# The edge pass of a four-network graph kernel: bfloat16 parts for two products, gathers written out, loads and adds in another order

## The chip, the cores and the metric

The kernel runs on one core of a Trainium2 chip. The metric is the device time of one execution in microseconds (us), as the median of several runs.

## What is computed

A graph of 3,125 nodes (128 features each) and 103,125 edges, sorted by destination, goes through four small graph networks, each with a residual and a layer norm behind it. The third network computes a message for every edge and sums the messages by destination; the per-edge time features that the fourth network needs are computed in the same pass over the edges. Cut to what matters here:

```python
def _L2_gnn_ref(x, node_attr, edge_src, edge_dst, edge_sh, edge_scalars, ...):
    sc0 = x0 @ W_sc0 * inv * a
    y0 = x0 @ W_l1_0 * inv * a
    y1 = jnp.einsum('nuc,uv->nvc', x1, W_l1_1) * inv * a[:, :, None]
    h = jax.nn.silu(edge_scalars @ W_fc1 / np.sqrt(10.0))      # 10 -> 100
    w = h @ W_fc2 / np.sqrt(100.0)                             # 100 -> 128
    x0e = y0[edge_src]
    x1e = y1[edge_src]
    m00 = w00 * x0e * sh0
    m11 = w11 * jnp.einsum('euc,ec->eu', x1e, sh1) / SQ3
    m01 = w01[:, :, None] * x0e[:, :, None] * sh1[:, None, :]
    m10 = w10[:, :, None] * x1e * sh0[:, :, None]
    sums = jax.ops.segment_sum(edge_feat, edge_dst, num_segments=n)
...
def _L3_gnn_ref(...):
    tw = edge_time[:, None] @ ta_w1 + ta_b1
    tw = jax.nn.relu(layer_norm(tw, ta_ln_w, ta_ln_b))
    tw = jnp.clip(jnp.tanh(tw @ ta_w2 + ta_b2), -3.0, 3.0)
...
x = _layernorm(x + _L0_gnn_ref(...))
x = _layernorm(x + _L1_gnn_ref(...))
x = _layernorm(x + _L2_gnn_ref(...))
x = _layernorm(x + _L3_gnn_ref(...))
```

## The kernel before

**Stages.** From the start of the span: a setup (to 130 us); a counting stage (130 to 850 us), in which TensorE builds a matrix of edge counts from one-hot tiles that VectorE makes; the first two networks as dense products with that matrix (851 to 1,562 us); the **edge pass** of the third network (1,617 to about 2,990 us); the dense end of the third network; and the fourth network with its gathers and its two weighted passes (to the end).

**Tiles and groups.** The edges are cut into 832 items of 128 edges, each belonging to one block of 128 destination nodes (a bucket). Four items are a group (`GROUP`), four groups (`QUADS`) a turn of 16 items (`RING`), so there are 52 turns and 208 groups. A group whose four items lie in one bucket has `quad_row` > 0, its features lie in one piece, and its four products accumulate in one PSUM place. A group that crosses from one bucket into the next is called mixed here: it takes the `Else` branches, item by item.

**The edge pass.** Each engine has its own program of steps, and `group_step` runs, in step k, each part on the group k minus its lag. On TensorE the parts of a step are, in this order: `hidden` (L867, group k: 10 features to 100 hidden values, 512 columns), `tw_first` (L911, group k: the first layer of the time features), `edge_w` (L876, group k-1: four matmuls, 100 to 128), `tw_second` (L918, group k-1), `by_dest` (L893, group k-3: four one-hot products, 256 columns each) and `tw_third` (L929, group k-2: four matmuls of 8 columns). All of them are float32. VectorE's parts are `tw_copy` (L1657, group k-3), `tw_relu` (L1649, group k), `messages` (L1606 to L1625, group k-2), `add_up` (L1631, or L1638 four times for a mixed group, group k-4) and `heads` (L1488, the one-hot rows of group k, and every second group L1452, which copies the row numbers of eight items into `idx_ring`). ScalarE does `silu` (L1160), `copy_w` (L1172, L1176) and `tanh` (L1182). GpSimd gathers the source rows of each item with an indirect DMA (L525), in a loop that waits for `idx_ring`.

**SyncE's queue.** `edge_turn` issues, for each group k: the time features of the group (L430, into one of two slots), once `tw_first` of group k-2 is done (`tw1`); then the edge features of the group (`features`, L434, four transfers of 5 KB, into one of four slots), once `hidden` of group k-4 is done. `hid_ps` counts the finished `hidden` products and starts at 4, so `hold(sp, S("hid_ps"), k + 1)` is a wait for `hidden` of group k-4. `hold` waits and then increments a semaphore that nothing reads.

**Waits between the engines.** `tw_first(k)` waits for its slot to be loaded (`tw_in0` or `tw_in1`) and for `tw_copy` of group k-3; `tw_relu(k)` waits for `tw_first(k)`; `by_dest` waits for the messages of its group. All parts of an engine run in the order in which they are written:

```python
parts = [(hidden, 0), (lambda i, k, g: tw_first(i, k, g, True), 0), (edge_w, 1), (tw_second, 1), (by_dest, 3),
         (tw_third, 2)]
```

## Time and profile before

| | |
|---|---|
| runs (3) | 5849.28, 5854.93, 5856.33 us, median 5854.93 |
| the profiled execution | 5843.95 us, of which the span is 5842.1 us |
| busy, share of the span | PE 67%, PEld 51%, DVE 54%, ACT 18%, POOL 46% |
| mean granted clock of TensorE | 0.785 of full speed |
| 1700 to 2300 us (inside the edge pass) | PE busy 569.66 of 600 us, DVE 408.92, ACT 214.36, POOL 363.15; granted clock 0.96; DMA engines 18% busy |
| chain that ended last | PE 44%, POOL 28%, issue 15%, DVE 5% |

The span runs from the first to the last instruction of one profiled execution. The chain that ended last is followed back from the last instruction: at each step to what released it, or to the instruction before it on its engine. A granted clock of 1.00 is 2.4 GHz, one of 0.50 is 1.2 GHz.

### The profile page before, as it was taken

What the parts mean: (1) busy time and instruction counts of PE and PEld (TensorE: products, weight loads), DVE (VectorE), ACT (ScalarE), POOL (GpSimd) and SP (SyncE); (2) the same over time, 40 slices, a digit from 0 to 9 for tenths busy, and PEclk for the clock granted to TensorE, in tenths of its full rate; (3) what the DMA queues carried; (4) which work ended last, traced back from release to release, by engine and by line L of the source; (5) the groups of instructions that cost most, each with busy time, mean ns of one, the idle gap of its engine ahead of it and who ended that gap; (6) DMA issues with size and microseconds to landing.
All of it is one profiled execution on the core that took longest, in us unless ns stands there. A gap on an engine that the chain in (4) does not pass through costs nothing.

```text
span 5842.1 us, 104832 instructions
## 1 busy us (share of the span) xinstructions
PE 3937.8 (67%) x26357; PEld 2998.3 (51%) x26358; DVE 3182.8 (54%) x7105; ACT 1046.0 (18%) x1928; POOL 2714.6 (46%) x2691
## 2 busy tenths in 40 slices
PE   0777769999889999999978561046665652066665
PEld 0666654555456666666755551035554551055554
DVE  4878871111166666666752895234444794344444
ACT  0334440001033333333321220000000220000001
POOL 2000000000056666665620677777772577777771
PEclk9999989999899999999987665556666665566656
DMA  3000000000111111111100555266773454456772
GB/s 52 23 0 0 0 0 1 12 1 1 47 43 46 46 46 46 47 47 46 48 23 26 106 108 165 58 173 173 192 195 93 92 107 113 126 156 189 194 190 60
DMA packets 514128, 451.25 MB, mean 77 GB/s; under 512 B 164803, under 2 KB 420291, under 8 KB 511334
## 3 DMA queue, kind: packets, MB, share of 16 engines
q0 software_dynamic: 86864, 172.48, 13.2%
q1 hardware_dynamic: 347958, 139.70, 9.3%
q10 hardware_dynamic: 79200, 137.73, 7.7%
q8 instruction: 56, 0.92, 0.1%
q14 instruction: 50, 0.41, 0.0%
HBM read 312.33 MB, written 137.31 MB: 77 GB/s over the span
## 4 chain that ended last, share of the span: by engine, by line
PE 44%; POOL 28%; issue 15%; DVE 5%; DMA 2%; ACT 2%; DVEq 2%; POOLq 0%; SPq 0%; ACTq 0%; PEldq 0%
POOL mem L525 25%; PE ps L729 8%; PE ps L719 7%; PE ps L893 6%; PE ps L911 3%; PE ps L876 3%; PE ps L867 3%; PE ps L918 3%; PE ps L929 2%; POOL gat L525 2%; PE ps L613 2%; PE ps L636 1%; PE ps L642 1%; DVE rings L1412 1%; PE ps L648 1%
## 5 line engine op out<-in xcount | busy, mean ns | idle before, releaser
L525 POOL DMA_INDIRECT mem<-tab,srcI x1616 | 1643.6, 1017 | 850.8 <-issue 488.0
L525 POOL DMA_INDIRECT rings<-tab,idx_ring x832 | 843.2, 1013 | 576.1 <-DVE idx_ring L1452 340.8
L687 PE MATMUL ps<-rings 128*128 128x128 f32 x3328 | 778.4, 407 | 442.5 <-DVE rings L1503 382.3
L687 PEld LDWEIGHTS ps<-rings 128*128 128x128 f32 x3328 | 667.5, 298 | 553.4 <-issue 553.3
L1488 DVE TENSOR_TENSOR rings<-iota,dloc 128x512 f32<-128x512 f32 x624 | 430.6, 691 | 659.3 <-PE ps L687 648.5
L525 POOL DMA_INDIRECT mem<-in_ea_rows,item_i x7 | 6.6, 944 | 1435.8 <-DVEq L1573 1434.0
L719 PE MATMUL ps<-rings,mem 128*128 128x128 bf16 x7488 | 498.0, 230 | 210.2 <-DVE rings L1412 145.5
L719 PEld LDWEIGHTS ps<-rings,mem 128*128 128x128 bf16 x7488 | 459.6, 103 | 248.6 <-DVE rings L1412 178.5
L1410 DVE TENSOR_SCALAR mem<-mem 128x1152 bf16<-128x1152 f16 x832 | 430.4, 517 | 132.7 <-PE ps L719 126.4
L729 PE MATMUL ps<-mem 128*128 128x512 fp8e4 (+1 forms) x2450 | 484.2, 360 | 24.7 <-ACT mem L1107 13.1
L893 PE MATMUL ps<-mem,rings 128*128 128x256 f32 x1664 | 399.0, 383 | 2.5 <-DVE mem L1631 2.5
L893 PEld LDWEIGHTS ps<-mem,rings 128*128 128x128 f32 x1664 | 321.7, 193 | 142.9 <-issue 109.3
L729 PEld LDWEIGHTS ps<-mem 128*128 128x128 bf16 x2450 | 227.3, 99 | 277.0 <-issue 23.2
L1050 ACT ACTIVATE mem<-mem 128x512 f32<-128x512 f32 (+1 forms) x63 | 35.1, 580 | 1770.1 <-DVE mem L1520 1770.1
L1649 DVE TENSOR_SCALAR mem<-ps 128x512 f32<-128x512 f32 x208 | 143.9, 692 | 343.9 <-PE ps L911 343.9
L655 PE MATMUL ps<-weights,small 128*4 128x128 f32 (+1 forms) x7 | 2.6, 373 | 468.6 <-DVE small L1696 468.6
L982 PE MATMUL ps<-mem 128*128 128x100 bf16 x3276 | 269.4, 274 | 69.5 <-DVE mem L1734 69.5
L1503 DVE TENSOR_TENSOR rings<-rings,mem 128x512 f32<-128x512 f32 x416 | 288.0, 693 | 34.4 <-DMA rings<-rows_d 33.9
L982 PEld LDWEIGHTS ps<-mem 128*128 128x128 bf16 x3276 | 255.4, 138 | 86.2 <-issue 65.3
L876 PEld LDWEIGHTS ps<-weights,mem 100*128 100x128 f32 x1664 | 234.5, 204 | 107.5 <-issue 107.5
L911 PE MATMUL ps<-mem 128*128 128x512 f32 x416 | 229.8, 636 | 62.5 <-DVE mem L1657 60.3
L1172 ACT ACTIVATE mem<-ps,mem 128x64 f32<-128x64 f32 x832 | 193.5, 315 | 389.3 <-PE ps L876 368.1
(306 smaller groups left out, 5693.2 us busy)
## 6 DMA issues: line engine op xcount, KB each, us to landing
...
mem<-in_ea10T SPq DMA_DIRECT2D x832, 5.0 KB
rings<-tab,idx_ring POOLq DMA_INDIRECT x832
...
```

Of the source, the lines that this page charges most:

```text
L525: pool.indirect_dma_start(dst, None, table, bass.IndirectOffsetOnAxis(index, 0)).then_inc(S(sem), 16)
L687: return pe.matmul(ps[:, bass.ds(place, P)], hot[:, u * P:(u + 1) * P], rows[:, u * P:(u + 1) * P], start=False, stop=False, skip_group_ch ...
L719: last = pe.matmul(packed_sum[:, k * P:(k + 1) * P], src_hot[:, c * CW + k * P:c * CW + (k + 1) * P], dst_hot[:, c * P:(c + 1) * P], start ...
L729: pe.matmul(ps[:, a:b], parts16[part][:, k * P:(k + 1) * P], counts[:, k, a:b], start=(part == 0 and k == 0), stop=False, skip_group_check ...
L876: last = pe.matmul(ps[:, 512 + j * P:512 + (j + 1) * P], hid_ring[:, ((g % 2) * GROUP + j) * P:((g % 2) * GROUP + j + 1) * P], w["wfc2"][0 ...
L893: last = pe.matmul(ps[:, o:o + 256], hot[:, u * P:(u + 1) * P], msg_ring[:, m:m + 256], start=(j == 0 or not together), stop=(j == GROUP - ...
L911: pe.matmul(tw1_ps, taln, tw_ring[:, g % 2 * TW_COLS:(g % 2 + 1) * TW_COLS], start=True, stop=True).then_inc(S("tw1"), 1)
L982: last = pe.matmul(z_candidates(j, j + 1), zhotT[:, (s * ZR + j) * P:(s * ZR + j + 1) * P], ztab[:, part * 100:(part + 1) * 100], start=(p ...
L1172: nc.scalar.activation(dst[:, 0:2 * MUL], src[:, 0:2 * MUL], ACT.Copy, scale=shT[:, bass.ds(k * (4 * GROUP) + 4 * j, 1)])
L1410: vec.tensor_scalar(src_hot[:, c * CW:(c + 1) * CW], node_iota16, src_col[:, bass.ds(i * RING + u, 1)], None, ALU.is_equal)
L1488: return vec.tensor_tensor(cut(hot[:, g * GROUP * P:(g + 1) * GROUP * P], P), iota[:].unsqueeze(1).to_broadcast([P, GROUP, P]), wide(dloc[ ...
L1503: vec.tensor_tensor(cut(group, C), cut(group, C), wide(pT[:, bass.ds(k * (4 * GROUP), 4 * GROUP)], C), ALU.mult).then_inc(S("item_ready"), 1)
```

## The change

**Bfloat16 parts.** The edge features, the time features and the two weight matrices that meet them are split into three bfloat16 parts each (`split`: a cast, a subtraction, a cast, a subtraction, on GpSimd). The weights are split in the setup. The features are split in 52 rounds of 128x208 numbers: SyncE loads a piece (`split_load`), GpSimd splits it, SyncE stores three parts to DRAM, and GpSimd starts a round once the stores of the round before have landed. These rounds stand behind `alt_flag` on both engines, which waits for the end of the counting stage, and on SyncE ahead of the loads for the second network. `hidden` becomes one bfloat16 product over 90 rows (3 parts of the weights by 3 parts of the features), `tw_first` one over 27 rows. The clearing of the two rings and a copy of the weights on VectorE go.

**Feature loads.** `feature_step` loads the features of a group as one transfer of 90 rows (four of them for a mixed group). Four groups are loaded ahead of the pass, and in `edge_turn` the step for group k+4 stands ahead of the load of the time features of group k.

**Gathers.** GpSimd's 832 gathers of the edge pass are written out, each with its fixed column of `srcI`, and wait on `msg` (the messages of four groups back) in place of `idx_ring`; L1452 goes.

**Adds.** `messages_and_sums` reads `quad_row` ahead of the messages. For a group with one bucket the add follows the messages as before; for a mixed group the four adds stand between the instructions of `messages`.

Cut to its core:

```diff
+LEAD = 4
+SPLIT = 208
+EA_SPLITS = 10 * EW // P // SPLIT
+TW_SPLITS = 3 * EW // P // SPLIT
+assert EA_SPLITS * SPLIT * P == 10 * EW and TW_SPLITS * SPLIT * P == 3 * EW
...
-        wfc1 = sb("wfc1", [P, 100])
+        hid_w = sb("hid_w", [90, 100], BF16)
+        tw1_w = sb("tw1_w", [27, P], BF16)
...
+        ea16_d = dram("ea16_d", [30, EW], BF16)
+        tw16_d = dram("tw16_d", [9, EW], BF16)
+        hid_w_d = dram("hid_w_d", [3, 10, 100], BF16)
+        tw1_w_d = dram("tw1_w_d", [3, 3, P], BF16)
...
-        tw_ring = G[3][:, 2 * TW_COLS:4 * TW_COLS]
+        tw_ring = G[3][0:27, 2 * TW_COLS:3 * TW_COLS].bitcast(BF16)
...
-        ea_ring = big[:, 6 * SLOT:6 * SLOT + RING * P]
+        ea_ring = big[0:90, 6 * SLOT:6 * SLOT + RING * P // 2].bitcast(BF16)
...
+            def split_load(n):
+
+                source, c = (io["ea10T"], n) if n < EA_SPLITS else (tw_d, n - EA_SPLITS)
+                flat = source.rearrange("r e -> (r e)").rearrange("(n p j) -> n p j", p=P, j=SPLIT)
+                sp.dma_start(split_in[n % 2], flat[c]).then_inc(S(f"split_in{n % 2}"), 16)
+
+            sp.wait_ge(S("tw_out"), 48)
+            for q in range(3):
+                sp.wait_ge(S("split"), 4 * 2)
+                sp.dma_start(hid_w_d[q], split16[q][0:10, 0:100]).then_inc(S("split_out"), 16)
+                sp.dma_start(tw1_w_d[q], tw1_parts[q]).then_inc(S("split_out"), 16)
+            sp.wait_ge(S("split_out"), 16 * 6)
+            for p in range(3):
+                load(hid_w[30 * p:30 * p + 30, :], hid_w_d.rearrange("q k c -> k q c"), "split_w_in")
+                load(tw1_w[9 * p:9 * p + 9, :], tw1_w_d.rearrange("q k c -> k q c"), "split_w_in")
+            split_load(0)
+            split_load(1)
...
+            for n in range(EA_SPLITS + TW_SPLITS):
+                sp.wait_ge(S("split"), 4 * (n + 3))
+                target, c, rows_in = (ea16_d, n, 10) if n < EA_SPLITS else (tw16_d, n - EA_SPLITS, 3)
+                for part in range(3):
+                    flat = target[part * rows_in:(part + 1) * rows_in].rearrange("r e -> (r e)").rearrange(
+                        "(n p j) -> n p j", p=P, j=SPLIT)
+                    sp.dma_start(flat[c], split16[part]).then_inc(S("split_out"), 16)
+                if n + 2 < EA_SPLITS + TW_SPLITS:
+                    split_load(n + 2)
+
...
-            sp.wait_ge(S("tw_out"), 48)
+            sp.wait_ge(S("split_out"), 16 * 3 * (EA_SPLITS + TW_SPLITS + 2))
             sp.wait_ge(S("scaled"), 1)
 
-            def edge_turn(i):
+            def feature_step(i, g):
+
+                def features(u, n, at):
+                    sp.dma_start(ea_ring[:, u * P:(u + n) * P], ea16_d[:, bass.ds(at, n * P)].unsqueeze(1)
+                                 .to_broadcast([30, 3, n * P])).then_inc(S(f"load_in{g}"), 16)
+
+                first = sp.value_load(quad_tile[0:1, bass.ds(i * QUADS + g, 1)], min_val=0, max_val=TILES)
+                with sp.If(first > 0):
+
+                    hold(sp, S("hid_ps"), i * QUADS + (g + 1))
+                    features(g * GROUP, GROUP, first * P)
+                    sp.sem_inc(S(f"load_in{g}"), 16 * (GROUP - 1))
+                with sp.Else():
+                    hold(sp, S("hid_ps"), i * QUADS + (g + 1))
+                    for j in range(GROUP):
+                        t = sp.value_load(tile_row[0:1, bass.ds(i * RING + g * GROUP + j, 1)], min_val=0,
+                                          max_val=TILES - 1)
+                        features(g * GROUP + j, 1, t * P + P)
+
+            def edge_turn(i, last=False):
                 for g in range(QUADS):
+                    if g + LEAD < QUADS:
+                        feature_step(i, g + LEAD)
+                    elif not last:
+                        feature_step(i + 1, g + LEAD - QUADS)
                     sp.wait_ge(S("tw1"), i * QUADS + (g + 1))
-                    sp.dma_start(tw_ring[0:3, g % 2 * TW_COLS:(g % 2 + 1) * TW_COLS],
-                                 tw_d[:, bass.ds(i * (QUADS * TW_COLS) + g * TW_COLS, TW_COLS)]).then_inc(S(f"tw_in{g % 2}"), 16)
-
-                    def features(u, columns):
-                        sp.dma_start(ea_ring[0:10, u * P:(u + 1) * P], columns).then_inc(S(f"load_in{g}"), 16)
-
-                    first = sp.value_load(quad_tile[0:1, bass.ds(i * QUADS + g, 1)], min_val=0, max_val=TILES)
-                    with sp.If(first > 0):
-
-                        hold(sp, S("hid_ps"), i * QUADS + (g + 1))
-                        for j in range(GROUP):
-                            features(g * GROUP + j, io["ea10T"][:, bass.ds(first * P + j * P, P)])
-                    with sp.Else():
-                        hold(sp, S("hid_ps"), i * QUADS + (g + 1))
-                        for j in range(GROUP):
-                            t = sp.value_load(tile_row[0:1, bass.ds(i * RING + g * GROUP + j, 1)], min_val=0,
-                                              max_val=TILES - 1)
-                            features(g * GROUP + j, io["ea10T"][:, bass.ds(t * P + P, P)])
+                    sp.dma_start(tw_ring[:, g % 2 * TW_COLS:(g % 2 + 1) * TW_COLS],
+                                 tw16_d[:, bass.ds(i * (QUADS * TW_COLS) + g * TW_COLS, TW_COLS)].unsqueeze(1)
+                                 .to_broadcast([9, 3, TW_COLS])).then_inc(S(f"tw_in{g % 2}"), 16)
...
+            for g in range(LEAD):
+                feature_step(0, g)
             edge_turn(0)
-            with sp.Fori(1, TURNS) as i:
+            with sp.Fori(1, TURNS - 1) as i:
                 edge_turn(i)
                 store_terms(i - 1, i * QUADS + 3)
+            edge_turn(TURNS - 1, last=True)
+            store_terms(TURNS - 2, STEPS - QUADS + 3)
...
+            def split(x, parts):
+
+                def then(ins):
+                    splits[0] += 1
+                    ins.then_inc(S("split"), 1)
+                    pool.wait_ge(S("split"), splits[0])
+
+                then(pool.tensor_copy(parts[0], x))
+                then(pool.tensor_tensor(x, x, parts[0], ALU.subtract))
+                then(pool.tensor_copy(parts[1], x))
+                then(pool.tensor_tensor(parts[2], x, parts[1], ALU.subtract))
...
+            for n in range(EA_SPLITS + TW_SPLITS):
+                pool.wait_ge(S(f"split_in{n % 2}"), 16 * (n // 2 + 1))
+
+                pool.wait_ge(S("split_out"), 16 * 3 * (n + 2))
+                split(split_in[n % 2], split16)
...
-            gather_pass(0, tabs[0])
+            for u in range(ITEMS_RUN):
+                k = u // GROUP
+                if u % GROUP == 0 and k >= QUADS:
+
+                    pool.wait_ge(S("msg"), k - QUADS + 3)
+                gather(rows[:, u % RING * P:(u % RING + 1) * P], tabs[0], srcI[:, u:u + 1], f"row_in{k % QUADS}")
...
-                pe.matmul(ps[0:100, 0:512], wfc1[:],
+                pe.matmul(ps[0:100, 0:512], hid_w[:],
                           ea_ring[:, g * GROUP * P:(g + 1) * GROUP * P], start=True, stop=True).then_inc(S("hid_ps"), 1)
...
-                pe.matmul(tw1_ps, taln, tw_ring[:, g % 2 * TW_COLS:(g % 2 + 1) * TW_COLS], start=True,
+                pe.matmul(tw1_ps, tw1_w[:], tw_ring[:, g % 2 * TW_COLS:(g % 2 + 1) * TW_COLS], start=True,
...
-            link(vec.tensor_copy(taln, taln_kept))
...
-            vec.memset(ea_ring, 0.0)
-            vec.memset(tw_ring, 0.0)
...
+            def add_together(k, g, one_bucket):
+                dve.wait_ge(S("sums_ps"), k + 3)
+
+                dve.wait_ge(S("summed"), k * GROUP + 2 * GROUP)
+                dst, o = sums_from_1[:, bass.ds(one_bucket * 256, 256)], sums_at(g, 0)
+                vec.tensor_tensor(dst, dst, ps[:, o:o + 256], ALU.add).then_inc(S("summed"), GROUP)
+
+            def add_tile(k, g, j):
+                b = dve.value_load(bk_row[0:1, bass.ds(k * GROUP + j, 1)], min_val=0, max_val=BUCKETS - 1)
+                dst, o = sums[:, bass.ds(b * 256, 256)], sums_at(g, j)
+                dve.wait_ge(S("sums_ps"), k + 3)
+                dve.wait_ge(S("summed"), k * GROUP + (j + 2 * GROUP))
+                vec.tensor_tensor(dst, dst, ps[:, o:o + 256], ALU.add).then_inc(S("summed"), 1)
+
...
+            def messages_and_sums(i, k, g):
+                one_bucket = dve.value_load(quad_row[0:1, bass.ds(k - 2, 1)], min_val=0, max_val=BUCKETS)
+                with dve.If(one_bucket > 0):
+                    messages(i, k, g)
+                    add_together(k - 2, g, one_bucket)
+                with dve.Else():
+                    messages(i, k, g, between=lambda j: add_tile(k - 2, g, j))
...
-                if g % 2 == 0:
-                    indices(i, g * GROUP)
...
+            full = [(tw_copy, 3), (tw_relu, 0), (messages_and_sums, 2), (heads, 0)]
             for g in range(QUADS):
-                group_step(0, g, parts, first=True)
+                group_step(0, g, parts if g < 4 else full, first=True)
             with dve.Fori(1, TURNS) as i:
                 for g in range(QUADS):
-                    group_step(i, g, parts)
+                    group_step(i, g, full)
```

How SyncE's queue issues in the edge pass (a step of the loop), before; `gat` and `mem` are the tables of first tiles that the branch and the addresses are read from:

```order
L430 DMA mem<-tw_d 3x512 [waits tw1]
L436 TENSOR_LOAD gat
L436 ISA x2
L437 COMPARE_AND_BRANCH
L434 ISA [waits hid_ps]
L434 DMA mem<-in_ea10T 10x128
```

In this order a step first loads the time features, then waits for `hid_ps` and loads the edge features (the second, third and fourth transfer follow). The same place after the change, one step:

```order
L476 TENSOR_LOAD gat
L476 ISA x2
L477 COMPARE_AND_BRANCH
L473 ISA [waits hid_ps]
L473 DMA mem<-ea_d 90x1x512
L477 UNCONDITIONAL_BRANCH
...
L482 UNCONDITIONAL_BRANCH
L496 DMA mem<-tw_d 27x1x512 [waits tw1]
```

The load of the time features (L496) has moved behind the wait for `hid_ps` and the feature transfer; the rows left out are the branch of a mixed group, with four register loads and four transfers. TensorE at the same place after the change, the start of a step in the loop (`hid_w` and `tw_w` are the split weights):

```order
L953 ISA [waits load_in0]
L954 MATMUL ps<-mem,hid_w 100x512 [waits silu]
L993 ISA
L995 REGISTER_ALU [waits tw_in0]
L998 MATMUL ps<-mem,tw_w 128x512 [waits tw_copied]
L963 MATMUL ps<-weights,mem 128x128 [waits w_copied,silu]
L963 MATMUL ps<-weights,mem 128x128 x3
L1005 MATMUL ps<-mem,weights 128x512 [waits tw_tanh,tw_relu]
```

Here nothing has moved against the kernel before: `hidden` comes first, and the wait for the time features (`tw_in0`) stands directly behind it.

## Rows read from the trace of the kernel before

**Rows 1.** The chain of waits from 2000 to 2013 us: start us, us, engine, line.

```profile
2006.74 0.79 PE ps L929 x8
2007.53 0.94 PE ps L867 x2
2008.47 0.86 PE ps L911 x2
2009.33 0.89 PE ps L876 x8
2010.22 0.86 PE ps L918 x2
2011.08 1.73 PE ps L893 x8
```

**Rows 2.** All instructions of line L867: duration ns min/median/max, first and last start us.

```profile
L867 PE MATMUL ps<-mem,wfc x416: 592/652/1173, 1617.2 to 2979.9; 128*100 128x512 f32 x139
```

**Rows 3.** Timeline around a mixed group: start us, us, engine, line, [idle before <-releaser].

```profile
1748.31 0.42 DVE L1638 TENSOR_TENSOR mem<-mem,ps 128x256 f32 x1 [0.79 <-PE ps L893]
...
1752.64 2.05 PE L911 MATMUL ps<-mem 128*128 128x512 f32 x2 [3.25 <-DVE mem L1657]
...
1760.68 1.08 PE L867 MATMUL ps<-mem,wfc 128*100 128x512 f32 x2
```

**Rows 4.** All instructions of line L1638, the adds of mixed groups.

```profile
L1638 DVE TENSOR_TENSOR mem<-mem,ps x80: 420/422/423, 1693.3 to 2935.1; 128x256 f32 x80
```

**Rows 5.** The chain of waits from 1236 us: 25 matmuls of 512 columns, 8-bit moving.

```profile
1237.22 5.40 PE ps L729 x25
```

**Rows 6.** Timeline of the edge pass's first groups, SyncE's queue and TensorE.

```profile
1614.05 1.82 SPq L434 DMA_DIRECT2D mem<-in_ea10T  x4
1616.41 0.25 SPq L430 DMA_DIRECT2D mem<-tw_d  x1
...
1622.66 1.74 SPq L434 DMA_DIRECT2D mem<-in_ea10T  x4
...
1624.61 0.26 SPq L430 DMA_DIRECT2D mem<-tw_d  x1
...
1625.64 1.10 PE L867 MATMUL ps<-mem,wfc 128*100 128x512 f32 x2 [0.58 <-DMA mem<-in_ea10T]
```

**Rows 7.** Timeline of SyncE's queue near 2000 us.

```profile
1999.57 4.30 SPq L434 DMA_DIRECT2D mem<-in_ea10T  x4
...
2009.50 0.25 SPq L430 DMA_DIRECT2D mem<-tw_d  x1
```

**Rows 8.** Timeline of TensorE in the counting stage (130 to 850 us), after idle times.

```profile
437.70 1.14 PE L719 MATMUL ps<-rings,mem 128*128 128x128 bf16 x9 [2.51 <-ACT ps L1096]
...
551.14 0.67 PE L719 MATMUL ps<-rings,mem 128*128 128x128 bf16 x9 [2.51 <-ACT ps L1096]
```

**Rows 9.** Timeline of TensorE at 1633 us.

```profile
1633.34 1.10 PE L911 MATMUL ps<-mem 128*128 128x512 f32 x2 [2.17 <-issue]
```

**Rows 10.** Two windows: us, busy us (x) of PE, PEld, DVE, ACT, POOL, PEclk, DMA share, GB/s.

```profile
409.70:413.50 3.80, 3.80 (x41) 3.80 (x42) 2.34 (x7) 3.77 (x4) 0.00 (x0) 0.56 0.00 0
1752.70:1758.00 5.30, 5.30 (x13) 3.23 (x14) 3.18 (x9) 1.19 (x5) 4.08 (x5) 0.50 0.17 44
```

**Rows 11.** Groups by line, GpSimd, 1640 to 2980 us: busy us, mean ns | idle before.

```profile
L525 POOL DMA_INDIRECT rings<-tab,idx_ring x813 | 822.8, 1012 | 518.8 <-DVE idx_ring L1452 289.0 <-issue 229.8
```

**Rows 12.** Timeline of VectorE, first and last instruction of one step.

```profile
2003.30 0.69 DVE L1649 TENSOR_SCALAR mem<-ps 128x512 f32<-128x512 f32 x1 [1.60 <-PE ps L911]
...
2007.65 0.19 DVE L1657 COPY mem<-ps 128x32 f32<-128x32 f32 x1
```

**Rows 13.** Timeline of SyncE's queue from 845 to 1160 us.

```profile
1114.53 0.33 SPq L348 DMA_DIRECT2D mem<-nodevec_d  x1
```

**Rows 14.** Timeline of VectorE at 1157 us.

```profile
1157.23 1.51 DVE L1551 TENSOR_TENSOR mem<-ps,node 128x512 f32<-128x512 f32 x2 [1.49 <-PE ps L814]
```

**Rows 15.** All transfers of tw_d, 3 stores of 416 KB among them.

```profile
DMA to landing us min/median/max: 2.4/3.8/4.3
```

39 lines of the change are left out of this document (26 added, 13 removed).

## Prediction

> **What bounds the kernel now.** I read first the chain of waits over two steps of the edge pass, since the change works there. In steady state it holds TensorE alone [rows 1]: the six parts of a step follow each other with no gap and take 0.94 + 0.86 + 0.89 + 0.86 + 1.73 + 0.79 = 6.07 us. The stage is longer than that: the 208 `hidden` products start from 1617.2 to 2979.9 us [rows 2], so a step takes 1362.7 / 207 = 6.58 us in the mean and the pass 208 x 6.58 = 1369 us. The timeline shows where the rest comes from. In a mixed group VectorE makes its four adds one after the other, TensorE's `tw_first` waits 3.25 us for `tw_copy` behind them, then runs at half clock, and the next `hidden` starts only at 1760.68 us [rows 3]. There are 80 such adds, so 20 mixed groups [rows 4], and 188 others.
>
> **What the change takes from TensorE.** A bfloat16 product of 512 columns should take what the 512-column products of the dense stage take: 25 in 5.40 us, 0.22 us each [rows 5]. `hidden` falls from 0.94 to 0.22 us and `tw_first` from 0.86 to 0.22 us. The work of a step falls from 6.07 to 0.22 + 0.22 + 0.89 + 0.86 + 1.73 + 0.79 = 4.71 us. If nothing else came in, 1.36 us of each step would be saved, and the stalls of the mixed groups as well.
>
> **The wait that comes in.** SyncE now issues the features of group k+4 ahead of the time features of group k. The features of group k+4 go into the slot of group k, so SyncE holds until `hidden(k)` is done. Only then can it load the time features of group k, and TensorE wants these for `tw_first(k)`, its very next instruction after `hidden(k)`. Before, that load was released by `tw_first(k-2)`, some two steps ahead. Behind `tw_first(k)` on TensorE stands everything else of the step, and VectorE's `tw_relu(k)` waits for it. So each step gets an idle time on the path, from the end of `hidden(k)` to the start of `tw_first(k)`:
> - SyncE wakes: the chain has `tw_first` ending at 9.33 [rows 1] and SyncE's next load starts at 9.50 [rows 7], 0.17 us;
> - one feature transfer: four were issued in 1.74 us [rows 6], 0.44 us each;
> - leaving the branch and preparing the next transfer: from 1615.87 to 1616.41, 0.54 us, or from 1624.40 to 1624.61, 0.21 us [rows 6]; I take 0.38;
> - the issue of the time features, 0.26 us [rows 6];
> - from the end of an issue to the product that waits for it: 1624.40 to 1625.64, 1.24 us [rows 6].
>
> Together 2.49 us. The next register load and branch run while TensorE works and cost nothing; that cover is 4 us long. A transfer of 90 rows may take longer to issue and to land than one of 10. Bounds for the idle time: 2.2 us with the shortest rows, and 3.5 us if the landing takes the 2.4 us that is the shortest for `tw_d` as the trace pairs it [rows 15]. I take 2.5, near the rows of the same queue in the same stage. The Trainium skill (DMA: Bandwidth & Descriptors, "Anatomy of one DMA") puts the fixed cost of a transfer at about 2 us; the trace shows 1.50 us from the start of the issue, and with 2 us the pass would be some 100 us longer than my sum.
>
> **The clock.** In the counting stage TensorE idles 2.51 us at each bucket's end. After it the first nine products mostly take 1.14 us, and sometimes 0.67 us [rows 8]; of the 22 such idle times that the timeline lists, 17 are followed by slow products. The granted clock is then 0.56 in the 3.8 us that follow [rows 10], near its lower level (1.2 GHz). After a mixed group's 3.25 us it is 0.50 for 5.3 us [rows 10]. Against it speaks one idle time of 2.17 us, after which `tw_first` ran at 1.10 us for its two products, at the upper level (2.4 GHz) [rows 9]. An idle time of 2.5 us in each step should thus cost the clock in most of them: 3.8 / 2 = 1.9 us, in 17 of 22, is 1.47 us per step. Bounds: nothing and 1.9.
>
> **Mixed groups.** The adds between the message instructions take VectorE's 3.25 us stall off the path. But SyncE's branch of a mixed group issues four transfers with a register load each in 4.30 us [rows 7], after a first register load of between 1.08 - 0.44 = 0.64 and 1.08 us by the same rows (4.30 / 4 and the plain issue), of which I take 0.79. The idle time before `tw_first` becomes 0.17 + 0.79 + 4.30 + 0.38 + 0.26 + 1.24 = 7.14 us, and the clock costs 5.3 / 2 = 2.65 us.
>
> **What lies beside other work.** GpSimd's gathers took (822.8 + 229.8) / 813 = 1.29 us each with their issue gap [rows 11], 5.18 us per group, whether the row numbers come from `idx_ring` or from `srcI`; a step of over 8 us hides them. VectorE's step, from `tw_relu` to the end of `tw_copy`, is 4.54 us [rows 12]; the branch that it now takes ahead of the messages hides under `tw_relu`. L1452 (0.17 us) and the two clearings saved there are worth nothing while TensorE waits for SyncE.
>
> **The splitting rounds.** 52 rounds start at about 851 us, when the flag is set, and SyncE's load of the degrees for the second network now stands behind them. Before it was issued at 1114.53 us [rows 13], and VectorE needs it at 1157 us [rows 14]. No arithmetic on GpSimd is in this trace. A round is four small operations (I estimate 2 us with their waits, from a VectorE add of 256 columns at 0.42 us [rows 3]) and three stores whose landing the next round awaits, 2.4 to 3.8 us [rows 15], with 0.7 us of issues ahead: 5.1 to 6.5 us. Fifty-two of them end between 1116 and 1189 us. I put the cost at nothing, 50 us at most: below about 5.6 us per round the second network does not wait. The Trainium skill (GPSIMD Engine Reference, "Performance versus the Vector engine") gives 4.5 us for an add of 2048 float32 per partition on GpSimd; by that an operation on 208 is an estimated 0.5 us before its fixed part, and the rounds would end near the point where they begin to cost. It changes my sum by no more than the bound above.
>
> **The sum.** Ordinary step: 4.71 + 2.49 + 1.47 = 8.67 us; 188 of them, 1630 us. Mixed: 4.71 + 7.14 + 2.65 = 14.50 us; 20 of them, 290 us. The pass takes 1920 us where it took 1369: 551 us more. The profiled execution took 5843.95 us, so 6395 us; it lies 11 us under the median of the runs, so I forecast **6400 us**. About 0.2% (12 us) is what a measurement of this kernel can tell from no change.
>
> **Rivals.**
> - *The clock holds.* Idle times of 2.5 us leave the upper level as the one of 2.17 us did. Speaks for it that the float32 products are dense; against it the 17 of 22. Ordinary steps 7.20 us, 1354 us, with the mixed ones 1644: 275 us more, about 6120 us (6040 to 6170). Chance 0.21.
> - *The transfers land late.* With 3.5 us of idle time and a lost clock in each step: 4.71 + 3.5 + 1.9 = 10.1 us, 1901 us, mixed 310 us, pass 2211 us, with 0 to 50 us for the rounds: about 6690 us. For it speaks that the feature transfer now has 90 rows of 1 KB and stands directly ahead; against it the DMA engines' 18% load. Chance 0.11.
> - *SyncE's hold is not tight*, and the kernel gets faster. If the time features were issued early, TensorE would no longer wait for SyncE, and the next limit is GpSimd's 5.18 us per group (VectorE's loop through `tw_first` is about 4.54 + 0.22 + 2 x 0.17 = 5.1 us). 208 x 5.18 = 1077 us and some 26 us for the mixed adds: 266 us less, about 5580 us. It decides by the idle time alone: with the clock kept, mixed steps near 12 us, the pass breaks even where 188 x (4.71 + idle) + 240 = 1369, at 1.3 us, and no path through SyncE in the rows is that short. Chance 0.07.
>
> **How the numbers follow.** The forecast's case has 0.60, the next three 0.21, 0.11 and 0.07, and 0.01 is left for a time within 0.2%. The forecast's own range is 6200 to 6550 us. The range that should hold the time 8 times in 10 reaches over the case with a kept clock and takes part of the late one: 6040 to 6650 us. Slower by over 0.2% 0.92, within it 0.01, faster 0.07.
>
> **What would show it.** Right: in the edge pass TensorE's 27-row product has an idle time of 2.2 to 3 us before it in each step, ended by the transfer from the split time features, and the chain of waits goes through that transfer and SyncE; `hidden` takes 0.2 to 0.45 us; the granted clock of the stage falls from 0.96 to 0.6 to 0.8; VectorE and GpSimd are below 60% busy in it; mixed groups have their longest wait at the same product. The dense stages of the first two networks keep their length. Wrong: a step near 5.2 us with GpSimd on the chain, a granted clock that stays above 0.9, or a second network that starts late.

## The result and the profile after

The changed kernel takes 7070.05 us (median of 4 runs, 7063.57 to 7074.78), the kernel before 5853.75 us beside it (5849.28 to 5856.33): a ratio of 1.2078, 95% interval 1.2059 to 1.2097. It is 1216 us slower. The forecast was 6400 us with a range of 6040 to 6650, so 546 us slower: the side and the mechanism are right, the size is less than half of what was measured. The profiled execution has a span of 7072.9 us.

Nearly all of it is in the edge pass (1222 us of the 1231 by which the spans of the two traces differ). All instructions of `hidden` (now L954; its row answers to [rows 2]) and the window of the pass (us, busy us of PE, PEld, DVE, ACT, POOL, granted clock, DMA share, GB/s):

```profile
L954 PE MATMUL ps<-mem,hid_w x208: 397/397/667, 1616.0 to 4200.7; 90*100 90x512 bf16 x104
```

```profile
1620.00:4200.00 2580.00, 1554.63 (x5739) 1122.43 (x5739) 931.85 (x2314) 509.02 (x1442) 876.76 (x822) 0.70 0.12 32
```

The pass starts where it did (1617.2 before) and lasts 4200.7 - 1616.0 = 2584.7 us where it lasted 1362.7: 1222 us more. A step is 12.49 us in the mean, before 6.58. TensorE is busy for 60% of the pass, VectorE and GpSimd for 36% and 34%: no engine is the bound. The page's chain of waits and costliest groups (the whole span; busy, mean ns | idle before, releaser) say who is waited for:

```profile
PE 46%; POOL 17%; issue 13%; DMA 8%; SPq 6%; DVE 5%; ACT 2%; DVEq 1%; ACTq 1%; POOLq 0%; PEldq 0%
...
L580 POOL DMA_INDIRECT rings<-tab,srcI x832 | 887.1, 1066 | 1739.5 <-DVE mem L1711 1514.9
...
L998 PE MATMUL ps<-mem,tw_w 27*128 27x512 bf16 x208 | 123.2, 592 | 1029.0 <-DMA mem<-tw_d 747.6
```

TensorE stands idle 1029 us ahead of the one product `tw_first` (L998), 748 us of it for the load of the time features and 281 us for VectorE's `tw_copy`; GpSimd's gathers now wait 1515 us for VectorE. The timeline of one ordinary step of the changed kernel (start us, us, engine, line, [idle before <-releaser]), the place of [rows 1]:

```profile
3007.02 0.40 PE L954 MATMUL ps<-mem,hid_w 90*100 90x512 bf16 x1
3007.20 0.19 DVE L1758 COPY mem<-ps 128x32 f32<-128x32 f32 x1 [2.74 <-PE ps L1016]
3007.67 0.94 SPq L473 DMA_DIRECT2D mem<-ea_d  x1
3009.15 0.83 SPq L496 DMA_DIRECT2D mem<-tw_d  x1
3011.53 0.60 PE L998 MATMUL ps<-mem,tw_w 27*128 27x512 bf16 x1 [4.11 <-DMA mem<-tw_d]
3012.06 2.08 PE L963 MATMUL ps<-weights,mem 100*128 100x128 f32 x8
...
3013.93 1.91 PE L1005 MATMUL ps<-mem,weights 128*128 128x512 f32 x2
...
3015.64 2.07 PE L980 MATMUL ps<-mem,rings 128*128 128x256 f32 x8
...
3017.54 0.95 PE L1016 MATMUL ps<-attw,mem 128*128 128x8 f32 x8
3018.35 0.40 PE L954 MATMUL ps<-mem,hid_w 90*100 90x512 bf16 x1
```

The loop of the forecast is there link by link: `hidden` ends at 7.42, SyncE issues the features at 7.67 and the time features at 9.15, and TensorE goes on at 11.53. Each link is longer than it was put: 0.25 us to wake, 0.94 for one feature transfer, 0.54 between the two, 0.83 for the time features, 1.55 from the end of that issue to the product, 4.11 in all. Then TensorE runs at half clock, 1.2 GHz: L963 takes 2.08 us and L1005 1.91, where the same lines take 1.16 and 1.02 us in steps without a wait (run 1 below), L980 is back at the upper level after its first products (2.07 us, and 1.89 in a step without a wait), and L1016 is at it. From the start of L998 to the next `hidden` it is 6.82 us here, and 4.70 us in steps without a wait. Every fourth step ends its wait otherwise:

```profile
3020.56 0.83 SPq L496 DMA_DIRECT2D mem<-tw_d  x1
3021.62 0.36 SPq L503 DMA_DIRECT2D ae_d<-mem  x1
3023.29 0.19 DVE L1758 COPY mem<-ps 128x32 f32<-128x32 f32 x1 [6.55 <-DMA ae_d<-mem]
3023.63 0.58 PE L998 MATMUL ps<-mem,tw_w 27*128 27x512 bf16 x1 [4.88 <-DVE mem L1758]
```

The store of the attention terms (L503) is issued behind both loads; `tw_copy` (L1758) may not write the ring before it has landed, and `tw_first` waits for `tw_copy`. A mixed group of the changed kernel, which answers to [rows 3, 7]:

```profile
2952.48 0.40 PE L954 MATMUL ps<-mem,hid_w 90*100 90x512 bf16 x1
...
2953.82 7.56 SPq L473 DMA_DIRECT2D mem<-ea_d  x4
2961.66 0.81 SPq L496 DMA_DIRECT2D mem<-tw_d  x1
2963.97 0.60 PE L998 MATMUL ps<-mem,tw_w 27*128 27x512 bf16 x1 [11.09 <-DMA mem<-tw_d]
```

Four transfers with their register loads now take 7.56 us of SyncE; they took 4.30 [rows 7].

Sorted by their length, the 207 steps of the trace are 187 of 11.80 us in the mean (4.28 us of idle time before L998) and 20 above 15 us, of 18.90 (11.39 idle): 187 x 11.80 + 20 x 18.90 = 2585 us, the whole pass.

### The profile page after: what moved, and what is told of

Read it like the earlier page. It is cut to its first block, busy times and chain, and to the rows that moved or that the text cites. A ratio compares the mean times of both kernels' runs of the same rounds, so it can differ in the third digit from the quotient of the medians.

```text
span 7072.9 us, 102749 instructions
## 1 busy us (share of the span) xinstructions
PE 4185.8 (59%) x25941; PEld 3188.0 (45%) x25942; DVE 3178.5 (45%) x6998; ACT 1063.2 (15%) x1928; POOL 2877.2 (41%) x2908
## 4 chain that ended last, share of the span: by engine, by line
PE 46%; POOL 17%; issue 13%; DMA 8%; SPq 6%; DVE 5%; ACT 2%; DVEq 1%; ACTq 1%; POOLq 0%; PEldq 0%
POOL mem L580 15%; PE ps L816 7%; PE ps L980 7%; PE ps L806 6%; PE ps L963 6%; DMA mem<-tw_d 5%; PE ps L774 5%; PE ps L1005 5%; SPq L473 4%; PE ps L1016 2%; PE ps L998 2%; PE ps L700 1%; DMA ae_d<-mem 1%; POOL gat L580 1%; PE ps L729 1%
## 5 line engine op out<-in xcount | busy, mean ns | idle before, releaser
L580 POOL DMA_INDIRECT rings<-tab,srcI x832 | 887.1, 1066 | 1739.5 <-DVE mem L1711 1514.9
L998 PE MATMUL ps<-mem,tw_w 27*128 27x512 bf16 x208 | 123.2, 592 | 1029.0 <-DMA mem<-tw_d 747.6
L980 PEld LDWEIGHTS ps<-mem,rings 128*128 128x128 f32 x1664 | 430.8, 259 | 272.1 <-issue 208.0
L998 PEld LDWEIGHTS ps<-mem,tw_w 27*128 27x128 bf16 x208 | 20.7, 99 | 1090.4 <-DMA mem<-tw_d 826.3
L980 PE MATMUL ps<-mem,rings 128*128 128x256 f32 x1664 | 510.4, 462 | 0.7 <-DVE mem L1718 0.7
L963 PE MATMUL ps<-weights,mem 100*128 100x128 f32 x1664 | 427.0, 437 | 0.0
L963 PEld LDWEIGHTS ps<-weights,mem 100*128 100x128 f32 x1664 | 366.3, 324 | 89.6 <-issue 89.6
L1005 PE MATMUL ps<-mem,weights 128*128 128x512 f32 x416 | 388.9, 1038 | 0.0
L602 POOL CAST mem<-mem 128x208 bf16<-128x208 f32 (+2 forms) x54 | 25.7, 475 | 878.1 <-issue 725.5
L816 PEld LDWEIGHTS ps<-mem 128*128 128x128 bf16 x2450 | 227.8, 99 | 279.4 <-issue 25.9
L1758 DVE COPY mem<-ps 128x32 f32<-128x32 f32 x208 | 39.7, 191 | 659.8 <-DMA ae_d<-mem 351.1
```

The lines of the kernel that those rows point to most:

```text
L580: pool.indirect_dma_start(dst, None, table, bass.IndirectOffsetOnAxis(index, 0)).then_inc(S(sem), 16)
L816: pe.matmul(ps[:, a:b], parts16[part][:, k * P:(k + 1) * P], counts[:, k, a:b], start=(part == 0 and k == 0), stop=False, skip_group_check ...
L963: last = pe.matmul(ps[:, 512 + j * P:512 + (j + 1) * P], hid_ring[:, ((g % 2) * GROUP + j) * P:((g % 2) * GROUP + j + 1) * P], w["wfc2"][0 ...
L980: last = pe.matmul(ps[:, o:o + 256], hot[:, u * P:(u + 1) * P], msg_ring[:, m:m + 256], start=(j == 0 or not together), stop=(j == GROUP - ...
L998: pe.matmul(tw1_ps, tw1_w[:], tw_ring[:, g % 2 * TW_COLS:(g % 2 + 1) * TW_COLS], start=True, stop=True).then_inc(S("tw1"), 1)
L1005: pe.matmul(tw2_ps, w["taw2"], tw_act[:, g % 2 * TW_COLS:(g % 2 + 1) * TW_COLS], start=True, stop=True).then_inc(S("tw2"), 1)
```

## The experiments

Every run is timed beside the kernel before on the same chip, and its ratio is to that. "Step" is the mean distance of `hidden` products in the trace.

**1. Is it the order of SyncE's queue?** The load of the time features goes ahead of the feature step, all else as changed.

```diff
                 for g in range(QUADS):
+                    (wait tw1; load the time features of group k)
                     if g + LEAD < QUADS:
                         feature_step(i, g + LEAD)
...
-                    (wait tw1; load the time features of group k)
```

> The changed kernel with one thing undone: in each step of SyncE the load of the time features stands ahead of the feature step, as before. If the order is the cause, the idle time ahead of the 27-row product (now 4.1 us) is gone, the granted clock of the pass is back above 0.9, and a step falls from 12.5 us to the 5.2 to 5.6 us that the gathers allow: pass 1080 to 1170 us, kernel about 5590 us. Rival, the broadcast transfers are themselves too slow to keep up: steps stay above 8 us and the kernel above 6150 us.

Measured: 6054.35 us, ratio 1.0352 (1.0334 to 1.0369), step 7.58. 1016 of the 1216 us are gone, but it isn't faster than before, so my figure was 460 us too low. The timeline shows ordinary steps of 5.3 us (hidden at 2000.15 and 2005.49), and then this:

```profile
2000.15 0.40 PE L954 MATMUL ps<-mem,hid_w 90*100 90x512 bf16 x1
...
2001.10 1.16 PE L963 MATMUL ps<-weights,mem 100*128 100x128 f32 x8
...
2002.10 1.02 PE L1005 MATMUL ps<-mem,weights 128*128 128x512 f32 x2
...
2006.18 0.92 SPq L473 DMA_DIRECT2D mem<-ea_d  x1
2007.66 0.36 SPq L503 DMA_DIRECT2D ae_d<-mem  x1
...
2009.28 0.19 DVE L1758 COPY mem<-ps 128x32 f32<-128x32 f32 x1 [3.50 <-DMA ae_d<-mem]
2009.61 0.58 PE L998 MATMUL ps<-mem,tw_w 27*128 27x512 bf16 x1 [3.72 <-DVE mem L1758]
2010.12 2.07 PE L963 MATMUL ps<-weights,mem 100*128 100x128 f32 x8
```

With the time features out of the way, the store is what stands behind the hold on the newest `hidden`. That step lasts until 2017.26, 11.8 us: (11.8 - 5.3) x 50 = 325 us. I had not foreseen this wait.

**2. Is it the tightness of the hold?** Three groups ahead, so that SyncE's hold was released a step ago.

```diff
-LEAD = 4
+LEAD = 3
```

> The changed kernel with LEAD = 3 in place of 4, one number: SyncE then holds for the hidden product of group k-1, which is long done, and the order is not touched. If the hold is what matters, as fast as the run with the time features first, 5550 to 5650 us. Rival, the position of the transfer matters and not the hold: stays near 7070 us.

Measured: 5754.84 us, ratio 0.9841 (0.9824 to 0.9857), step 6.18. One number takes away 1315 us and makes the kernel faster than before. The expected range was missed by 100 us, in the mixed groups: the ordinary steps are 5.32 us with 0.21 idle, the others, near a mixed group, 11.9. In 12 of these the wait ends with the time features, since four feature transfers (7.58 us from 2005.94) are ahead of them on SyncE (2013.80); in the others it ends with VectorE's `tw_copy`:

```profile
2005.94 7.58 SPq L473 DMA_DIRECT2D mem<-ea_d  x4
...
2013.80 0.81 SPq L496 DMA_DIRECT2D mem<-tw_d  x1
```

**3. Does the order alone do it?** The kernel before (float32, four transfers of 10 rows, its own gathers and adds) with nothing but four groups loaded ahead.

```diff
 def edge_turn(i, last=False):
     for g in range(QUADS):
+        if not last:
+            feature_step(i + 1, g)
         (wait tw1; load the time features of group k)
-        (features of group k)
```

> The kernel before with this one part of the change: features four groups ahead and ahead of the time features, still float32, four transfers of 10 rows. It measures the idle time as I summed it from the rows of before. My terms: idle 2.5 us, step 6.07 + 2.5 and up to 1.9 for the clock, 8.6 to 10.5 us, kernel 6280 to 6680 us. If the missing size of my forecast lies in the larger transfers, the idle here is 2.5 us and not 4.1. Rival, the order costs nothing by itself: 5854 us.

Measured: 7222.25 us, ratio 1.2342 (1.2322 to 1.2363), some 540 us above the end of the expected range and slower than the whole change.

```profile
2018.55 1.08 PE L875 MATMUL ps<-mem,wfc 128*100 128x512 f32 x2
...
2019.88 1.74 SPq L430 DMA_DIRECT2D mem<-in_ea10T  x4
2022.06 0.24 SPq L450 DMA_DIRECT2D mem<-tw_d  x1
2023.48 2.07 PE L919 MATMUL ps<-mem 128*128 128x512 f32 x2 [3.85 <-DMA mem<-tw_d]
2025.34 1.91 PE L884 MATMUL ps<-weights,mem 100*128 100x128 f32 x8
```

Here the four transfers are 1.74 us and the time features 0.24, and the idle time is 3.85 us, nearly that of the changed kernel. So the order alone costs 1373 us here, and the rest of the change gives some of it back. The expected 2.5 us of idle time had one transfer of 0.44 us in it, and this kernel has four: with their 1.74 us the forecast's own terms give 3.79 us, and 3.85 was measured. The terms taken from the trace of before thus hold for the transfers of before. It also shows what the half clock does to float32: `tw_first` 2.07 us, and the step from 2018.55 to 2031.25 is 12.7 us, where 6.07 + 3.85 = 9.9 would be left at full clock.

**4. Is it the form of the transfers?** The changed kernel with plain two-dimensional loads of 90 and 27 rows in place of loads that repeat each source row three times. They read other columns (the output is not the reference's); the bytes are the same.

```diff
-    sp.dma_start(ea_ring[...], ea16_d[:, bass.ds(at, n * P)].unsqueeze(1).to_broadcast([30, 3, n * P]))
+    sp.dma_start(ea_ring[...], (90 plain rows of ea16_d)[:, bass.ds(i * TW_COLS, n * P)])
...
-    sp.dma_start(tw_ring[...], tw16_d[:, ...].unsqueeze(1).to_broadcast([9, 3, TW_COLS]))
+    sp.dma_start(tw_ring[...], (27 plain rows of tw16_d)[:, bass.ds(i * TW_COLS, TW_COLS)])
```

> The changed kernel with both loads of the loop as plain two-dimensional pieces of 90 and 27 rows; it reads other columns of the same DRAM tensors, so the features are not those of the group. The broadcast form issues in 0.94 and 0.83 us, while plain stores of 128 rows issue in 0.43. If the form is what costs, the issues fall to about 0.3 to 0.4 us each, the idle from 4.1 to about 3 us, and the kernel to about 6800 us. Rival, the number of rows costs: 7070 us.

Measured: 6662.73 us, ratio 1.1393 (1.1374 to 1.1412), step 10.51.

```profile
3013.03 0.38 SPq L473 DMA_DIRECT2D mem<-ea_d  x1
3013.92 0.28 SPq L497 DMA_DIRECT2D mem<-tw_d  x1
3015.54 0.38 PE L998 MATMUL ps<-mem,tw_w 27*128 27x512 bf16 x1 [2.76 <-DMA mem<-tw_d]
```

The issue of 90 rows falls from 0.94 to 0.38 us and that of 27 rows from 0.83 to 0.28: the number of rows doesn't make the issue long, the form of the source does. (The repeating source also has one dimension more; which of the two counts was not separated.) The idle time of ordinary steps falls from 4.28 to 3.05 us, and that of mixed ones from 11.39 to 7.26, close to the 7.14 of the forecast. 407 us of the 1216 are the form. That is 137 us more than I expected; the idle time came out as expected, but from `tw_first` to the next `hidden` it is 6.66 us in the mean, where the changed kernel has 7.11.

**5. Both cures at once**, `LEAD = 3` and the time features first.

> The changed kernel with both mendings: LEAD = 3 and the time features loaded ahead of the feature step. With LEAD = 3 alone a step is 6.18 us in the mean but 5.3 us in ordinary groups; the rest are mixed groups, where four broadcast transfers (7.6 us) stand ahead of the next time features. If that is where the rest goes, the load of the time features no longer waits for them: mean step 5.3 to 5.6 us, kernel 5570 to 5640 us. Rival, the rest is VectorE's step with the adds in it: within 30 us of 5755 us.

Measured: 5706.45 us (5700.55 to 5714.23), ratio 0.9758 (0.9745 to 0.9772), step 5.90, the best but for run 11, which ties with it. It beats both kernels, but lies 66 us above the expected range, and it is not within 30 us of 5755 either. Ordinary steps are 5.30 us and the granted clock of the pass is 0.94; what kept it from 5600 are some 25 steps of 10.3 us, most of them at the mixed groups. In nearly all of them it is VectorE that ends the wait:

```profile
1988.78 0.40 PE L954 MATMUL ps<-mem,hid_w 90*100 90x512 bf16 x1
1988.81 0.42 DVE L1725 TENSOR_TENSOR mem<-mem,ps 128x256 f32 x1
...
1989.80 0.42 DVE L1725 TENSOR_TENSOR mem<-mem,ps 128x256 f32 x1
...
1990.81 0.68 DVE L1576 TENSOR_TENSOR rings<-iota,dloc 128x512 f32<-128x512 f32 x1
...
1991.41 0.18 DVE L1758 COPY mem<-ps 128x32 f32<-128x32 f32 x1
1991.65 0.39 PE L998 MATMUL ps<-mem,tw_w 27*128 27x512 bf16 x1 [2.48 <-DVE mem L1758]
```

The four spread adds (L1725) lengthen the messages, `tw_copy` (L1758) comes later, and TensorE waits 2.48 us, after which L1005 runs at half clock here too (1.91 us from 1993.25). In the mean such a wait is 3.2 us (23 steps), and it was 3.0 in the 20 mixed groups of the kernel before. Spread or not, the adds are VectorE's work ahead of `tw_copy`.

**6 and 7. What the two small parts are worth.** From run 5, once the adds in a row again, once the gathers by `idx_ring` in a loop again.

```diff
-                    group_step(i, g, full)
+                    group_step(i, g, parts)
```

```diff
-            for u in range(ITEMS_RUN):
...
+            gather_pass(0, tabs[0])
```

> As e5_both, but the four adds of a mixed group stand one after the other behind the messages, as in the kernel before. Prices the spreading alone. If the stall of mixed groups was VectorE's row of adds, it comes back: 3 to 6 us in each of 20 groups, 60 to 120 us more than e5_both. Rival, GpSimd bounds the pass and takes it in: within 20 us of e5_both.

> As e5_both, but the gathers in the loop that waits for idx_ring, with its copy on VectorE every second group, as in the kernel before. In the kernel before GpSimd idled 289 us for that copy in the pass while TensorE was the bound. If the wait binds once a step is 5.3 us, 50 to 200 us more than e5_both; if the ring of eight items is far enough ahead, within 20 us.

Measured: 5720.09 us, ratio 0.9778 (0.9765 to 0.9792), and 5721.49 us, ratio 0.9781 (0.9768 to 0.9795). Each part gives about 14 us, at the limit of what these intervals separate (they overlap), and the spreading far less than the 60 us or more that I expected. For the gathers it is the second case of the expectation: the ring of eight items is far enough ahead.

**8. Is it the clock?** The changed kernel with 14 extra bfloat16 products in each step, ahead of the wait for the time features, their result thrown away: the idle time is filled, the loads are as they were.

```diff
                 pe.wait_ge(S("tw_copied"), k + 1)
+                for _ in range(14):
+                    pe.matmul(tw1_ps[0:100, :], hid_w[:], ones[0:90, :].bitcast(BF16), ...)
+                pe.wait_ge(S(f"tw_in{g % 2}"), ...)
```

> The changed kernel with 14 extra bfloat16 products of 512 columns (of a constant operand, into PSUM that the 27-row product then overwrites) in the idle time between the hidden product and the wait for the time features; nothing else differs. At the upper level of the clock they take 14 x 0.22 = 3.0 us of the 4.1 us. The wait stays, the clock should not be lost: if the lost clock is worth some 3 us per step, the step falls from 12.5 to about 9 to 9.5 us, kernel 6350 to 6500 us. Rival, the idle time alone explains the step: 7070 us or more.

Measured: 7077.96 us, ratio 1.2100. No gain, against a theory that asked for 600 us. But the trace of this kernel does not speak for the rival either:

```profile
3004.66 0.40 PE L955 MATMUL ps<-mem,hid_w 90*100 90x512 bf16 x1
...
3005.23 3.22 PE L999 MATMUL ps<-ones,hid_w 90*100 90x512 bf16 x14 [0.17 <-DVE mem L1762]
...
3013.76 0.40 PE L955 MATMUL ps<-mem,hid_w 90*100 90x512 bf16 x1
...
3019.46 6.21 PE L999 MATMUL ps<-ones,hid_w 90*100 90x512 bf16 x14 [5.31 <-DVE mem L1762]
```

The ordinary step is 9.10 us (4.66 to 13.76), and was 11.3 or more. In every fourth step the extra products themselves stand behind `tw_copy`'s wait for the store, start after 5.31 us of idle time at half clock and put 6.21 us on the path: that step is 19.2 us long. The experiment had a fault, not yet the theory.

**9. The two small parts alone.** The kernel before with the fixed gathers and the spread adds, float32 and the old order.

```diff
-            gather_pass(0, tabs[0])
+            for u in range(ITEMS_RUN):
...
-                    group_step(i, g, parts)
+                    group_step(i, g, full)
```

> The kernel before with two of the change's four parts, the gathers at fixed places and the spread adds; the products stay float32 and the order of SyncE's loads stays the old one. Theory (these two parts are worth about 14 us each, as they were when they were taken out of the version with both cures, and the bfloat16 products give back what is left, about 115 us, net of the splitting rounds): 5815 to 5835 us, step 6.4 to 6.5 us. Rival (the float32 kernel has TensorE as the end of its steps, so that work taken off GpSimd and VectorE is hidden whole): 5850 us, the same as before. Second rival (they are worth more here, since the step of before also waits for VectorE and GpSimd): 5750 us.

Measured: 5831.95 us, ratio 0.9954 (0.9937 to 0.9970): 23 us, as expected. The bfloat16 parts in a good order (run 5 against this one, 0.9758 / 0.9954) are thus worth 2%, some 115 us net of the splitting rounds; in this figure is also what the order of the loads in run 5 gives against that of before, which no run took apart.

**10 and 11. Is the store the second wait?** Run 1 and run 5 with the store of the terms ahead of that turn's last feature load.

```diff
                 for g in range(QUADS):
+                    if g == QUADS - 1 and not first:
+                        store_terms(i - 1, i * QUADS + 3)
...
                 edge_turn(i)
-                store_terms(i - 1, i * QUADS + 3)
```

> The changed kernel with the time features' load ahead of the edge features' (as in the run before that did this alone, 6054 us) and in addition the store of the attention terms ahead of that turn's last load of features instead of behind it. Theory (every fourth step took 11.8 us instead of 5.3, since that store stood behind the features' hold and VectorE's copy waits for it): these 50 steps fall to 5.3, 50 x 6.5 = 323 us off, so 5730 us (5690 to 5780), and no wait of VectorE's copy for the store is left in ordinary groups. Rival (the store is not what those steps wait for, but the features' issue and the half clock behind the idle): within 50 us of 6054.

> The version with both cures (three groups ahead, time features' load first, 5706 us) with the same move of the store. Theory (three groups ahead, the store's wait is short already: VectorE waits for it 24.5 us in 8 places, all near two-bucket groups): 5680 to 5706 us. Rival (nothing is left of the wait on the critical path, VectorE ends the two-bucket steps anyway): 5706, the same.

Measured: 5772.73 us, ratio 0.9857 (0.9841 to 0.9874), step 6.21; the store was 282 us of run 1, and with it gone four groups ahead is faster than before too. And 5702.54 us, ratio 0.9741 (0.9725 to 0.9757), which can't be told from run 5: with three groups ahead the store is hardly ever late.

**12. Fewer extra products, and none in the fourth step.**

```diff
-                for _ in range(14):
+                if g < 3:
+                    for _ in range(9): ...
```

> The changed kernel with 9 extra products of 90 x 512 bfloat16 (their result is thrown away) between the hidden product and the wait for the time features, in three of every four groups: not in the group whose copy waits for the store. The run with 14 of them in every group took 7078 us, the same as without; its ordinary steps took 9.1 us at the full clock against 11.3 before, and what they gave was lost where the products started at half clock behind the store's wait (6.2 us of products each). Theory (the idle time is 4.0 us however busy TensorE is, and the half clock costs 2.2 us in each step beside it): per turn of four steps about 43 us instead of 48, so 6800 us (6720 to 6900). Rival (the time goes where the loads go, and the clock behind it costs nothing): 7070.

Measured: 7032.44 us, ratio 1.2014 (1.1994 to 1.2034), 38 us below the changed kernel, not 270. Its rows say why:

```profile
3003.42 2.15 PE L999 MATMUL ps<-ones,hid_w 90*100 90x512 bf16 x9
3007.96 0.60 PE L1002 MATMUL ps<-mem,tw_w 27*128 27x512 bf16 x1 [2.40 <-DMA mem<-tw_d]
3008.50 2.08 PE L964 MATMUL ps<-weights,mem 100*128 100x128 f32 x8
```

After 9 products 2.40 us of idle time are left here, 1.75 to 2.48 in the 128 steps of this kind, and after each of them the clock falls: these steps lose 1.6 us or more behind `tw_first`.

**13 and 14. Store early, without and with the 14 products.** The question left open was how much of the loss is the clock. Moving the store takes the fault out of run 8.

> The changed kernel, with the store of the attention terms alone moved ahead of that turn's last load of features. Theory (the wait for the store, 4.9 us in every fourth step, only takes the place of a wait for the time features that would be 4.1 us long): that step goes from 12.9 to about 11.5 us, and the wait for the time features takes it over: 50 x 1.4 = 70 us off, 7000 us (6980 to 7030). Rival (the store's wait is a cost of its own, as it was with the time features loaded first, where its move gave 280 us): 6790.

> The changed kernel with the store moved as in the run beside it, and with the 14 extra products of 90 x 512 bfloat16 (result thrown away) ahead of the wait for the time features in every group. Now no group has a wait ahead of these products, so they run at the full clock (3.2 us inside an idle time of 4.0), and with 14 of them only 0.6 us of idle are left, against 2.0 to 2.4 with 9, where the clock was still lost. Theory (the half clock costs 2.2 us and more in each step): ordinary steps 9.1 us, 188 x 9.1 + 20 x 16.5 = 2040 us of pass against 2600 in the changed kernel, so 6510 us (6450 to 6600), 450 to 550 below the run beside it. Rival (TensorE's clock isn't what makes the steps longer than their idle time): the same as the run beside it.

Measured, 13: 7070.07 us, ratio 1.2096 (1.2076 to 1.2116): not 70 us less, nothing. Its waits over the pass (us in total, times, longest) show the wait changing its owner:

```profile
PE ps L998 <- DMA mem<-tw_d: 1006.9, 204, 11.7
PE ps L998 <- DVE mem L1758: 0.8, 3, 0.3
```

In the changed kernel these were 747.6 and 281.1. In run 1 the same store cost 282 us, since nothing else was late there; here the time features are.

Measured, 14: 6623.69 us, ratio 1.1330 (1.1311 to 1.1349), 446 us less than run 13, though TensorE has 2856 products more to do.

```profile
3041.65 3.22 PE L999 MATMUL ps<-ones,hid_w 90*100 90x512 bf16 x14 [0.17 <-DVE mem L1762]
3045.47 0.38 PE L1002 MATMUL ps<-mem,tw_w 27*128 27x512 bf16 x1 [0.60 <-DMA mem<-tw_d]
```

```profile
1620.00:3700.00 2080.00, 1763.01 (x8353) 1163.86 (x8353) 895.02 (x2252) 479.36 (x1401) 852.23 (x799) 0.92 0.14 38
```

Ordinary steps are 9.28 us against 11.81 in run 13, the granted clock is 0.92 against 0.70. The 110 us over my figure are in 24 steps of 18.4 us at and beside the mixed groups. In 12 of them the extra products end long before the time features come, and 7.6 to 8.5 us of idle time still take the clock. The gain can also be read directly: from the start of `tw_first` to the next `hidden` an ordinary step takes 7.21 us in run 13 and 4.72 in run 14, while from `hidden` to `tw_first` it is 4.60 and 4.56 us. So the half clock costs 2.4 to 2.5 us in each ordinary step and some 450 us in all ordinary steps, and the rival, that the steps are only as long as their idle time makes them, is refuted.

## Why the prediction was right or wrong

**Right.** The mechanism and the sign. TensorE's wait at `tw_first`, ended by the time features, through SyncE's hold on `hidden(k)`: runs 1, 2 and 3 take it away or bring it in alone. VectorE and GpSimd below 60% busy, `hidden` at 0.40 us, the chain through `tw_first`'s transfer (5% of the span) and SyncE (6%), the granted clock at 0.70, the dense stages unchanged, the splitting rounds at no cost. Of the forecast's signs one did not come: the idle time is 4.1 us and more, not 2.2 to 3, and in 52 of the 207 steps it ends with `tw_copy` behind the store, a wait that the forecast did not have (run 13 shows that it costs this kernel nothing by itself). Of the rounds the trace shows 51 waits of GpSimd for its stores, a round of 5.2 us (866.4 to 1131.7 us for 51 rounds), and casts of 0.36 us and subtractions of 0.58 us (medians) in them; the edge pass still starts at 1616.0 us. For an operation of that size the estimate by the Trainium skill (GPSIMD Engine Reference, "Performance versus the Vector engine") was 0.5 us before its fixed part, and the 0.58 us of the trace agree with it.

**Wrong: three terms of the sum for an ordinary step.** The forecast's step was 8.67 us, the measured one 11.80.

| Term | forecast | measured | from |
|---|---|---|---|
| TensorE's work at full clock | 4.71 | 5.11 | run 2: 5.32 less 0.21 idle |
| idle time before `tw_first` | 2.49 | 4.28 | after, mean of 187 steps |
| the clock | 1.47 | 2.41 | from `tw_first` to the next `hidden`, 7.11 us, less 4.70 in steps without a wait; by run 14 against 13, 2.53 |
| step | 8.67 | 11.80 | |

- *"one feature transfer ... 0.44 us each"* and *"the issue of the time features, 0.26 us"*. They are 0.94 and 0.83. I took the issue time from transfers of another form and wrote only that "90 rows may take longer"; the row count was the wrong suspect (run 4), and the word in the diff that mattered was `to_broadcast`. These two are 1.07 of the 1.79 us. The rest is 0.16 between the two issues, 0.08 to wake, 0.31 from the issue's end to the product, and a longer wait in every fourth step. From the start of the issue to the product it is 2.38 us, with 1.50 in the trace of before. The plain form of run 4 takes 1.62 us (3013.92 to 3015.54), near my 1.50. The Trainium skill's fixed cost of about 2 us (DMA: Bandwidth & Descriptors, "Anatomy of one DMA") is given there for transfers that GpSimd issues, and these are SyncE's: it lies nearer to the repeating form than my 1.50, but not for a reason that the section gives.
- *"3.8 / 2 = 1.9 us, in 17 of 22, is 1.47 us per step"*. After 4.1 us of idle time the clock is gone in every ordinary step of the loop, and what follows loses 2.4 us, so that it is slow for 4.8 us in the mean. The 3.8 us of [rows 10] came from another stage after shorter idle times, so neither their length nor their share of cases held, and the upper bound of 1.9 was no bound. The other window of [rows 10], 5.3 us from this very pass, stood beside it and gives 2.65 us. (The trace has 24 of the idle times of 2.51 us, and 19 of them are followed by slow products, not 17 of 22; the share is the same.)
- *"A bfloat16 product ... 0.22 us each"*. The 0.22 was a row of 25 products back to back [rows 5]. A single one between other work takes more: in run 2 it is 0.41 us from the start of `hidden` to that of the next product without the idle time, 0.30 us for `tw_first`, and the four float32 matmuls of `edge_w` behind it take 1.00 us where the chain of before has 0.89. That is 0.19 + 0.08 + 0.11, with 0.02 in the other parts 0.40 us per step; why the single ones take longer was not tested.

Together 3.13 us, 588 us over the pass.

**Wrong: the mixed groups' "four transfers with a register load each in 4.30 us".** They take 7.56 us for the same reason, a repeating source each (run 4, with plain ones, has 7.26 us of idle time in the 20 mixed steps, near the 7.14 of the forecast). Idle time 11.39 for 7.14, clock 2.40 for 2.65: 18.90 us for 14.50, 88 us in all. 588 + 88 = 676 us, for an error of 670. That the spread adds take VectorE's stall off the path did not hold either: run 6 finds 14 us for them, and in run 5, where SyncE is out of the way, TensorE still waits for `tw_copy` at the mixed groups. In the changed kernel the wait for SyncE is longer than that one and covers it.

**Where the 1216 us come from**, then: idle time of TensorE ahead of `tw_first` 1029 us; the half clock 2.4 x 207 = 497 us; less (6.07 - 5.11) x 207 = 199 us of TensorE's work, and less the (6.58 - 6.07) x 207 = 106 us by which the pass of before was longer than its ordinary steps. That is 1221 us, for a pass that is 1222 us longer.

**The rivals.** "The transfers land late" had the right direction and allowed 3.5 us of idle time, but charged it to landing; most of it is issue. "The clock holds" is refuted by the granted clock of 0.70 and the slow rows behind each wait; run 14 puts the price on it. "SyncE's hold is not tight" is what run 2 builds: a step of 5.3 us, near the 5.18 for it, but 27 steps at mixed groups are 6.6 us longer than that, 178 us where I put 26, so 5755 us where I had 5580. That rival left out that four feature transfers outlast a step on SyncE, and that VectorE's adds are late in any order.

**Run 3 against the same sum.** Run 3 was above its expected range. By its trace TensorE waits 946.7 us ahead of `tw_first` (665.9 for the time features, 280.8 for the copy behind the store), and the pass is 1374 us longer; 1374 + 106 - 947 = 533 us, 2.6 us per step, are left. The trace divides them: from the start of `tw_first` to the next `hidden` it is 7.56 us, and 5.15 in the ordinary steps of before, so 2.4 us are the half clock, as in the changed kernel; the other 0.17 us lie between `hidden` and `tw_first` (1.09 us from start to start without the idle time, 0.92 before): the end of `hidden` no longer overlaps with `tw_first`.

**Not settled.** No run showed why a repeating source takes SyncE longer to issue, nor whether it is the repetition or the additional dimension that counts.
